# A four-layer graph network: two stores moved, and the third layer's sums woven between its edge products

### What is the reference?

```python
h = relu(layernorm(x)); x = x + root_and_relations(h, type8)   # layer 1: 8 relations, mean per relation
h = relu(layernorm(x)); x = x + bases(h, type16)               # layer 2: 2 bases, 16 types
h = relu(layernorm(x)); x = x + tensor_product(h, attr9)       # layer 3: messages only, no dense term
h = relu(layernorm(x)); x = x + gated(h)                       # layer 4: attention, GRU update, batch norm

# layer 3
out = segment_sum(tensor_product(h[src], edge_attr, weights), dst, num_segments=N) / sqrt(10)
# layer 4
messages = (xs @ W_msg + b_msg) * sigmoid(xs @ W_att[:d] + xd @ W_att[d:] + b_att)
gi = segment_sum(messages, dst) @ W_ih.T + b_ih;  gh = x @ W_hh.T + b_hh
r = sigmoid(i_r + h_r); z = sigmoid(i_z + h_z); n = tanh(i_n + r * h_n)
h_new = (1 - z) * n + z * x        # then batch norm over the nodes
```

### Which lines change?

- Layer 2 (kind 1): the store of a step's result is issued by GpSimd, after the gather of the step, instead of by SyncE.
- Gated layer: SyncE stores in step i the result of step i - 1, not that of step i.
- Layer 3 (kind 2): TensorE does `node_sums(i, 0)` between the products of the edge tiles 0, 1 and 2, 3. Ahead of the sums it multiplies the node rows by the identity into the same bank, so that the sums add to them; ScalarE copies the bank to the result in place of VectorE's `residual`. ScalarE and VectorE handle the messages in the same two pairs. The result's scales are made two steps behind, and it is stored two steps behind.

```diff
@@ -787,13 +787,14 @@
-            def sums(pe, i, c, bank, node_w):
+            def sums(pe, i, c, bank, node_w, added=False):
...
                         pe.matmul(o, nhT[:, c, j * P:(j + 1) * P], node_w, start=True, stop=False)
-                    mm = pe.matmul(o, sel[:, c, j, :], win[:, i.phase, c * J + j, 0:D], start=node_w is None, stop=True)
+                    mm = pe.matmul(o, sel[:, c, j, :], win[:, i.phase, c * J + j, 0:D], start=node_w is None and not added,
+                                   stop=j == J - 1 or not added)
                 return mm
@@ -814,6 +815,7 @@
                 row_w = MW if kind == 0 else D
+                stored = 2 if kind == 2 else 1
@@ -875,6 +877,10 @@
+                    def store(i):
+                        wait_apart(pool, s["o_sh"], i.value + 1)
+                        pool.dma_start(row_tile(x_out, i), res[:, i.phase]).then_inc(st[i.phase], 16)
+
                     for e in range(GATHERED):
@@ -891,7 +897,11 @@
                             selections(pool, sel_made, s["ndone"], i.plus(1), 1, copied, fresh)
+                        if kind == 1 and i.at_least(1):
+                            store(i.plus(-1))
                     steps(body)(pool)
+                    if kind == 1:
+                        store(number(LAST))
@@ -935,18 +945,20 @@
                             load_rows(sp, s["ndone"], ms, wl, i.plus(AHEAD), row_w)
-                        if i.at_least(1):
-                            store(i.plus(-1))
+                        if kind != 1 and i.at_least(stored):
+                            store(i.plus(-stored))
                         if has(i, LEAD):
...
                     steps(body)(sp)
-                    store(number(LAST))
+                    if kind != 1:
+                        for i in range(ITERS - stored, ITERS):
+                            store(number(i))
                     for a in range(BUFS):
...
                 def act_program(act):
-                    def edge_relu(e):
+                    def edge_relu(e, ks=range(J)):
                         a = e.par
@@ -955,14 +967,14 @@
                             act.wait_ge(s["etr"], e.value - 1)
-                        for k in range(J):
+                        for k in ks:
                             rs, sh = ((e_rs[:, a, k:k + 1], e_sh[:, a, k:k + 1]) if kind == 0 else
...
-                    def edge_messages(e):
-                        for k in range(J):
+                    def edge_messages(e, ks=range(J)):
+                        for k in ks:
                             t = e.value * J + k
@@ -1036,6 +1048,15 @@
                             act.activation(hT[:], psum[:, 0, :], ACT.Copy).then_inc(s["eev"], 1)
+
+                    def bring_result(i, c):
+                        if c == 0 and i.at_least(BUFS):
+
+                            act.wait_ge(st[i.phase], i.lap * 16)
+                        act.wait_ge(s["ndone"], i.value * 2 + (c + 1))
+                        act.activation(res[:, i.phase, c * J:(c + 1) * J, 0:D],
+                                       psum[:, 5 + c, :].rearrange("p (j d) -> p j d", j=J),
+                                       ACT.Copy).then_inc(s["res"], 1)
@@ -1067,13 +1088,19 @@
                             if has(i, LEAD):
-                                edge_messages(i.plus(LEAD))
+                                edge_messages(i.plus(LEAD), (0, 1))
+                            if has(i, LEAD + 2):
+                                edge_relu(i.plus(LEAD + 2), (0, 1))
+                            bring_result(i, 0)
+                            if has(i, LEAD):
+                                edge_messages(i.plus(LEAD), (2, 3))
                             if has(i, LEAD + 1):
                                 edge_evacuate(i.plus(LEAD + 1))
+                            if has(i, LEAD + 2):
+                                edge_relu(i.plus(LEAD + 2), (2, 3))
+                            bring_result(i, 1)
                             if i.at_least(1):
                                 root_half(act, "o", NT, i.plus(-1))
-                            if has(i, LEAD + 2):
-                                edge_relu(i.plus(LEAD + 2))
                             return
@@ -1147,7 +1174,7 @@
                                 add_up(e, k - 1)
-                        if kind == 2:
+                        if kind == 2 and ks[-1] == J - 1:
                             add_up(e, J - 1)
@@ -1226,7 +1253,8 @@
                     def finish(i, c):
-                        residual(i, c)
+                        if kind != 2:
+                            residual(i, c)
                         if c in sel_on_dve and has(i, 1):
@@ -1243,19 +1271,31 @@
                             return
-                        if kind == 2 and has(i, LEAD):
-                            edge_messages(i.plus(LEAD))
+                        if kind == 2:
+                            if has(i, LEAD):
+                                edge_messages(i.plus(LEAD), (0, 1))
+                            finish(i, 0)
+                            if i.at_least(2):
+                                scale_half(dve, "o", NT, i.plus(-2))
+                            if has(i, LEAD):
+                                edge_messages(i.plus(LEAD), (2, 3))
+                            if i.at_least(1):
+                                result_stats(i.plus(-1))
+                            finish(i, 1)
+                            return
                         if i.at_least(1):
...
                             bring_hT(i.plus(LEAD + 1))
-                        if kind == 1 and has(i, LEAD):
+                        if has(i, LEAD):
                             edge_messages(i.plus(LEAD))
...
                     steps(body)(dve)
+                    if kind == 2:
+                        scale_half(dve, "o", NT, number(LAST - 1))
                     result_stats(number(LAST))
@@ -1274,7 +1314,7 @@
-                    def edge_products(e):
+                    def edge_products(e, ks=range(J)):
                         if kind != 2 and e.at_least(1):
@@ -1323,7 +1363,11 @@
                             pe.wait_ge(s["res"], i.value * 2 + (c - 1))
-                        sums(pe, i, c, 5 + c, node_w if dense else None).then_inc(s["ndone"], 1)
+                        if kind == 2:
+                            pe.wait_ge(nl[i.phase], i.lap * 16 + 16)
+                            pe.matmul(psum[:, 5 + c, :], ident[:], nx_[:, i.phase, c * J:(c + 1) * J, 0:D],
+                                      start=True, stop=False)
+                        sums(pe, i, c, 5 + c, node_w if dense else None, kind == 2).then_inc(s["ndone"], 1)
@@ -1340,10 +1384,12 @@
                             if has(i, LEAD):
-                                edge_products(i.plus(LEAD))
+                                edge_products(i.plus(LEAD), (0, 1))
+                            node_sums(i, 0)
+                            if has(i, LEAD):
+                                edge_products(i.plus(LEAD), (2, 3))
                             if has(i, LEAD + 1):
                                 edge_transpose(i.plus(LEAD + 1))
-                            node_sums(i, 0)
                             node_sums(i, 1)
@@ -1426,6 +1472,11 @@
+                    def store_new(i):
+                        wait_apart(sp, s["new"], i.value * 2 + 2)
+                        sp.dma_start(newT[:, bass.ds(i.value * (NT * P), NT * P)],
+                                     newT_now[:, i.phase]).then_inc(st[i.phase], 16)
+
                     for i in range(NODES_AHEAD):
@@ -1440,10 +1491,10 @@
                             store_messages(sp, s["msg"], ms, i.plus(LEAD_G), D)
-                        wait_apart(sp, s["new"], i.value * 2 + 2)
-                        sp.dma_start(newT[:, bass.ds(i.value * (NT * P), NT * P)],
-                                     newT_now[:, i.phase]).then_inc(st[i.phase], 16)
+                        if i.at_least(1):
+                            store_new(i.plus(-1))
                     steps(body)(sp)
+                    store_new(number(LAST))
                     for a in range(BUFS):
```

### What did one profiled run look like?

The page is one execution under the profiler, slowest core; times in us unless marked ns, Lnnn a source line. Parts: engine busy times, 40 slices in busy tenths (PEclk is TensorE's granted clock), DMA queues, the critical chain, the costliest instruction groups (busy, mean ns, idle before and its releaser), DMA issues. The chain is left out here.

```text
span 2752.2 us, 57824 instructions
## 1 busy us (share of the span) xinstructions
PE 2129.2 (77%) x13342; PEld 1722.1 (63%) x13342; DVE 2055.0 (75%) x5000; ACT 1742.0 (63%) x4659; POOL 1421.1 (52%) x1878
## 2 busy tenths in 40 slices
PE   1689999999678888846667663888888888898454
PEld 0689999999668888835666652555555555554333
DVE  6579999999747777658999993677777777776332
ACT  0355665666468888746666643788777777786332
POOL 0566667675465545037777755755444544410122
PEclk9999999999979999968988985999999999999555
DMA  0456666666558888737878873554444444442998
GB/s 15 109 155 178 191 186 184 192 178 183 178 159 255 264 265 265 236 116 213 248 241 240 244 228 121 151 147 140 138 139 139 140 139 138 139 130 88 386 409 333
DMA packets 495817, 522.88 MB, mean 190 GB/s; under 512 B 56056, under 2 KB 410880, under 8 KB 495680
## 3 DMA queue, kind: packets, MB, share of 16 engines
q1 hardware_dynamic: 457264, 430.58, 48.9%
q0 software_dynamic: 38416, 90.78, 12.6%
HBM read 339.91 MB, written 181.24 MB: 189 GB/s over the span
## 5 line engine op out<-in xcount | busy, mean ns | idle before, releaser
L864 POOL DMA_INDIRECT wide<-x_w,src_at x392 | 380.2, 970 | 173.2 <-issue 83.9
L796 PE MATMUL psum<-wide,sel 128*128 128x128 f32 x2352 | 428.8, 292 | 22.4 <-POOL sel L766 10.2
L796 PEld LDWEIGHTS psum<-wide,sel 128*128 128x128 f32 x2352 | 358.4, 208 | 28.0 <-issue 17.8
L795 PE MATMUL psum<-w_all,nhT 128*128 128x128 f32 x1568 | 313.4, 282 | 62.6 <-DMA wide<-rows_later 46.6
L795 PEld LDWEIGHTS psum<-w_all,nhT 128*128 128x128 f32 x1568 | 242.6, 195 | 74.5 <-issue 33.3
L1172 DVE TENSOR_TENSOR wide<-psum,wide 128x512 f32<-128x512 f32 x294 | 201.5, 685 | 67.4 <-PE psum L796 66.9
L766 POOL TENSOR_SCALAR sel<-ids,rel_now 128x128 f32<-128x128 f32 x392 | 232.3, 605 | 20.1 <-POOL rel_now L760 10.1
L1406 POOL DMA_INDIRECT wide<-x_w,src_at x196 | 196.6, 1003 | 84.6 <-issue 44.8
L864 POOL DMA_INDIRECT wide<-in_x,src_at x196 | 190.1, 970 | 86.8 <-issue 46.1
L1406 POOL DMA_INDIRECT wide<-x_w,dst_at x196 | 197.7, 1009 | 64.4 <-issue 62.9
L834 DVE BATCH_NORM_STATS2 o_st<-wide 128x6 f32<-128x256 f32 x588 | 205.7, 413 | 0.5 <-DVE wide L1172 0.3
(11 more groups left out here) (180 smaller groups left out, 5714.4 us busy)
## 6 DMA issues: line engine op xcount, KB each, us to landing
wide<-x_w SPq DMA_DIRECT2D x196, 520.0 KB, 11.8
x_w<-wide SPq DMA_DIRECT2D x147, 520.0 KB, 3.1
wide<-rows_later SPq DMA_DIRECT2D x1176, 64.0 KB
rows_later<-wide SPq DMA_DIRECT2D x147, 256.0 KB, 3.4
wide<-rows_first SPq DMA_DIRECT2D x392, 64.5 KB
wide<-in_x SPq DMA_DIRECT2D x49, 512.0 KB
newT<-wide SPq DMA_DIRECT2D x49, 512.0 KB, 3.2
wide<-newT SPq DMA_DIRECT2D x49, 512.0 KB, 11.6
```

Of the source, the lines that this page charges most:

```text
L795: pe.matmul(o, nhT[:, c, j * P:(j + 1) * P], node_w, start=True, stop=False)
L796: mm = pe.matmul(o, sel[:, c, j, :], win[:, i.phase, c * J + j, 0:D], start=node_w is None, stop=True)
L864: pool.indirect_dma_start(gx_[:, e.phase, k, :], None, x_in, bass.IndirectOffsetOnAxis(src_at[:, a, k:k + 1], 0)).then_inc(ga[a], 16)
```

### How fast was the old version?

| | |
|---|---|
| time, median of 3 runs | 2756.97 us (2755.84 to 2763.09) |
| profiled execution: its own time | 2753.69 us |
| profiled execution: span in the trace | 2752.2 us |
| mean granted clock of TensorE | 0.906 |
| busy: TensorE, VectorE, ScalarE, GpSimd | 77%, 75%, 63%, 52% |
| HBM read and written | 339.91 MB, 181.24 MB |

### What was predicted before the run?

It took TensorE's wait for rows (gated layer), VectorE then SyncE's issues (layer 3) and SyncE's issuing (layer 2) as limits: 65 + 30 + 20 = 115 us off 2757 gives 2642 us, 8 times in 10 between 2610 and 2695.

### Faster or slower?

The kernel now needs 2.9% less time.

The kernel takes 2681.14 us (median of 4 runs, 2673.95 to 2682.13) against 2757.72 us before (2755.84 to 2763.09): 76.6 us less. The ratio, taken over the single runs and not of the two medians, is 0.9714 (95% interval 0.9692 to 0.9736). The profiled execution took 2681.93 us with a span of 2679.8 us, against a span of 2752.2.

What follows compares the result with a forecast made beforehand.

Steps and rivals of the forecast that it cites:

- The gated layer, forecast 65 us: Gated fourth layer: storing one step later ends TensorE's wait for rows, 85 us; 65 counted after new ScalarE and VectorE waits.
- Layer 2, forecast 20 us: Second layer: giving the store to GpSimd frees 0.4 to 0.6 us a step of SyncE, about 20 us.
- Layer 3, forecast 30 us less: Third layer: residual leaves VectorE, the bound; SyncE's issues then stop the gain at about 0.65 us a step, 30 us.
- The chain between TensorE, ScalarE and VectorE: Third layer: new order ties three engines together, adding 2 us a step; with two other setbacks, kernel ends near 2800 us.

### Why the forecast of 2642 us came out at 2681

**The main cause of the measured 76.6 us is SyncE's queue of DMA issues, its order in the gated layer and its length in layer 2.** With the gated layer's store alone put one step later the kernel took 2701.3 us, 53.6 us less than before; with layer 2's store given to GpSimd as well it took 2670.6 us, 30.7 us less again. The third part, the woven layer 3, gave 10.5 us back: the whole change took 2681.1 us. The parts sum to 73.8 us, counted from the 2754.9 us that the kernel before took beside these runs.

The forecast's number lay inside its range of 2610 to 2695 us, but not because all of its steps held. It was 39 us too low; the error in the third layer alone is 39 to 40 us, and the other two, 11 to 13 us too much and about 10 too little, happened to cancel. That the number lay inside is in part luck, then: the range was wide enough for a third layer that became slower, for a cause that the forecast does not name.

**The gated layer, forecast 65 us: right in mechanism, a little large.** The message rows' loads stood behind a store that waited for the same step's result, and TensorE waited once a step for those rows, 70.9 us in 700. With the store moved that wait was 5.9 us, a single one. TensorE rose from 611 to 668 us busy of 700, so at 95% it is now nearly full. The forecast took the wait as 85 us on 47 steps and counted 65, for new waits on ScalarE and VectorE; 52 to 54 us came back, so that markdown was too small.

**Layer 2, forecast 20 us: right in mechanism, too small.** The forecast counted 0.4 to 0.6 us a step for one store fewer on SyncE; 29 to 31 us on 49 steps are about 0.6. No engine was over about 87% busy, and in 280 us SyncE waited only once:

```profile
SPq L733 <- DVE wide L1127: 0.3, 1, 0.3
```

It issued all the time: 8 loads of rows in 4.0 us, about 2 us ahead of them, and the rest. One of its steps before, from a store of the messages (L733) to the next, with the store of the result at L919:

```profile
985.69 0.40 SPq L733 DMA_DIRECT2D rows_later<-wide  x1
986.45 0.53 SPq L915 DMA_DIRECT2D wide<-x_w  x1
989.05 3.98 SPq L746 DMA_DIRECT2D wide<-rows_later  x8
993.23 0.36 SPq L919 DMA_DIRECT2D x_w<-wide  x1
993.88 0.41 SPq L733 DMA_DIRECT2D rows_later<-wide  x1
...
1001.78 0.41 SPq L733 DMA_DIRECT2D rows_later<-wide  x1
```

And after, without it:

```profile
985.62 0.41 SPq L733 DMA_DIRECT2D rows_later<-wide  x1
986.38 0.33 SPq L925 DMA_DIRECT2D wide<-x_w  x1
987.94 4.50 SPq L746 DMA_DIRECT2D wide<-rows_later  x8
992.75 0.41 SPq L733 DMA_DIRECT2D rows_later<-wide  x1
...
1000.14 0.41 SPq L733 DMA_DIRECT2D rows_later<-wide  x1
```

These steps took 8.2 and 7.9 us before and 7.1 and 7.4 us after. The store with its gap had taken 0.65 us of each (993.23 to 993.88). That the queue paced layer 2 is read from these traces and fits the size; no run changed the queue's length in another way.

**Layer 3, forecast 30 us less, measured 9 to 10 us more: the step that failed.** The forecast said that VectorE was the bound, with 336.5 of 350 us, and that once its residual (the addition of the node's own row), 1.37 us a step, was gone SyncE's queue would be the next, 0.65 us lower. That step failed twice. SyncE's queue was not next: it waited 55.9 us of 350 for messages after the change. The next engine was GpSimd, which the forecast passed over, as it shows 269.8 us busy of 350. But GpSimd's idle time in that window (72.1 + 8.1 us) is its own: 0.82 us after an index copy, 0.30 us between two gathers, 0.20 us ahead of the selections. Busy and own gaps come to all 350 us. Its shortest steps are 8.49 or 8.50 us, before and after the change, against a mean of 8.68 before. That could have been read from the trace of the kernel before, in the idle column of GpSimd's groups.

The runs bear this out from both sides. With one more selection a step on GpSimd, 0.6 us that nobody uses, the kernel before became 22.8 us slower, or close to 0.6 us on each of the 40 steps in which GpSimd also gathers, so it had no room there. With GpSimd's selections, the 0/1 matrices that pick the rows of a sum, moved to VectorE the changed kernel fell from 2681.1 to 2651.9 us; the same move in a kernel whose residual was still on VectorE made it slower, 2695.2 against 2670.6 us. So the two engines were both at the bound. The residual's removal is worth some 40 us when GpSimd is relieved (the kernel 2695.2 to 2651.9 us, the third layer in the traces 501.0 to 461.2), and while it is not, the layer becomes 9 us longer (480.6 to 489.4). The chain between TensorE, ScalarE and VectorE that the forecast named as its danger is not what held the layer at 8.9 us: with the woven order kept and GpSimd relieved the step fell to 8.3 us, with VectorE at 94%. Whether that chain holds back the last few per cent stays open.

**Why it became slower and not merely no faster.** The new order puts a selection that VectorE makes, 0.67 us with both inputs in SBUF, at the same time as GpSimd's four: in 23 steps of 32, against 2 of 34 before. Those four take 2.36 us alone and mostly 2.65 or 2.88 us under it, on average 662 instead of 600 to 604 ns each, and since GpSimd paces the layer, 0.25 us a step is lost, 10 us on 40 steps, where the layer became 9.3 us longer. With VectorE's selection moved to another place in its step, they went back to 600 ns, layer 3 from 489.4 to 475.6 us, and the kernel from 2681.1 to 2670.6 us. As the ratios' intervals of these two kernels overlap a little, it is the trace that carries this point. The Trainium skill, "SBUF — State Buffer", section "SBUF: two separate sides", says that a VectorE instruction with two SBUF inputs and a GpSimd instruction that reads SBUF take a shared pair of ports as an exclusive lock: whichever starts first has it for the whole instruction, and the other fully blocks. The trace agrees with that for GpSimd: a selection of its own that started while VectorE's ran ended 0.47 us after it (19 cases in 300 us), where it takes 0.59 us alone, so GpSimd lost all but about 0.12 us of what was left of VectorE's, mostly 0.29 to 0.52 us. It does not agree for VectorE, whose selection began inside one of GpSimd's, with no idle time ahead of it, and still took 0.67 to 0.69 us.

### What carries over to other kernels?

An engine's room in a stage is its window less its busy time less the gaps that it makes itself; a GpSimd with gathers can be 77% busy and full, and the idle column of its groups ("issue", or its own last copy) tells. When a stage has two engines within a few per cent of its step, price a change by what is left on the second, and move work off both together. On an in-order queue that issues DMAs, a store that waits for a result belongs one step later, so that it does not hold up the loads queued behind it.

### What did the runs show of the hardware?

- One gather of 128 rows of 520 bytes took GpSimd 0.94 us (the first of four 1.03 us) and a gap of 0.30 us to the next; four, with their index copy and its 0.82 us, took 5.8 us of its step where VectorE's selection lengthened none of them.
- GpSimd is slowed by VectorE's selection, which has two SBUF inputs: four 128x128 selections took up to 2.88 instead of 2.36 us, a gather's issue up to 1.43 instead of 1.03 us, while VectorE's own time stayed at 0.67 us.
- SyncE's queue had hardly a wait in layer 2 (0.3 us in 280), and as these traces read it was the layer's limit: eight 64 KB loads took 4.0 us to issue, a store about 0.4 us, and one store fewer a step gave 30.7 us on 49 steps, 0.63 us each.
